# Two strips of 8 and 6 slots instead of 7 and 7 in an iterated convolution kernel

## The diff under test

The cut between the strips becomes a constant of 8. `h` then has strips of 8 and 6 slots, the ratio of 8 and 7. Buffers and banks that had one size for both strips are sized for the larger, or are laid out over all 14 slots and cut per strip; each of the last stage's tiles has the size of its strip (448 columns for A, 336 for B, both 392 before). The number of instructions and their order stay.

```diff
-H_CUT = (0, SLOTS // 2, SLOTS)
-R_CUT = (0, SLOTS // 2, R_SLOTS)
-H_STRIP = SLOTS // 2
-R_STRIP = R_SLOTS - SLOTS // 2
+CUT = 8
+H_CUT = (0, CUT, SLOTS)
+R_CUT = (0, CUT, R_SLOTS)
+H_MOST = max(CUT, SLOTS - CUT)
+R_MOST = max(CUT, R_SLOTS - CUT)
...
-    y_dram = nc.dram_tensor("y_scratch", (STRIPS, 128, GROUPS, H_STRIP * W), f32, kind="Internal").ap()
+    y_dram = nc.dram_tensor("y_scratch", (128, GROUPS, SLOTS * W), f32, kind="Internal").ap()
...
-        m_n, m_y = sb("m_n", [C, STRIPS, 4, MT]), sb("m_y", [C, STRIPS, 4, MT])
+        m_n, m_y = sb("m_n", [C, 4, SLOTS * W]), sb("m_y", [C, 4, SLOTS * W])
...
         def conv_bank(s, g):
-            return bank(GROUPS * s + g, H_STRIP)
+            return bank(GROUPS * s + g, h_size(s))
...
+        def mlp_size(t):
+            return h_size(t // 4) * W
+
+        def mlp_tile(buffer, t):
+            s, j = divmod(t, 4)
+            return buffer[:, j, H_CUT[s] * W:H_CUT[s + 1] * W]
...
             def channel_sum(it, s):
                 pe.wait_ge(usum_ready, it * STRIPS + s + 1)
-                ones_sum(sum_bank(s, H_STRIP), [usum[:, h_slots(s), :]]).then_inc(chan_done, 1)
+                ones_sum(sum_bank(s, h_size(s)), [usum[:, h_slots(s), :]]).then_inc(chan_done, 1)
...
                 for c in range(HT):
                     last = pe.matmul(hidden_bank(t, c), w1_sb[:, 128 * c:128 * (c + 1)],
-                                     m_n[:, t // 4, t % 4, :], start=True, stop=True)
+                                     mlp_tile(m_n, t), start=True, stop=True)
```

More of the change, by code:

```diff
@@ L38 @@
 HT = HID // 128
-MT = H_STRIP * W
+MT = H_MOST * W
 MLP_TILES = STRIPS * 4
@@ L58, in build_nnmf_block @@
     AX = mybir.AxisListType
-    y_dram = nc.dram_tensor("y_scratch", (STRIPS, 128, GROUPS, H_STRIP * W), f32, kind="Internal").ap()
-    n_dram = nc.dram_tensor("n_scratch", (STRIPS, 128, GROUPS, H_STRIP * W), f32, kind="Internal").ap()
+    y_dram = nc.dram_tensor("y_scratch", (128, GROUPS, SLOTS * W), f32, kind="Internal").ap()
+    n_dram = nc.dram_tensor("n_scratch", (128, GROUPS, SLOTS * W), f32, kind="Internal").ap()
     x_q = x.rearrange("(g c) (k j) w -> j c g k w", g=GROUPS, j=4)
@@ L90, in build_nnmf_block @@
         r_odd = sb("r_odd", [128, GROUPS, SLOTS, WP])
-        seed = sb("seed", [128, STRIPS, SEEDS, R_STRIP, W])
-        xseed = sb("xseed", [128, STRIPS, SEEDS, R_STRIP, W])
+        seed = sb("seed", [128, STRIPS, SEEDS, R_MOST, W])
+        xseed = sb("xseed", [128, STRIPS, SEEDS, R_MOST, W])
         usum = sb("usum", [128, SLOTS, W])
@@ L95, in build_nnmf_block @@
         work = sb("work", [128, R_SLOTS, W])
-        square = sb("square", [128, PLANES, R_STRIP, W])
+        square = sb("square", [128, PLANES, R_MOST, W])
         wt_t = sb("wt_t", [128, 2, GROUPS, 3, 2, Q], f16)
@@ L109, in build_nnmf_block @@
         b2_sb = sb("b2_sb", [C, 1])
-        m_n, m_y = sb("m_n", [C, STRIPS, 4, MT]), sb("m_y", [C, STRIPS, 4, MT])
+        m_n, m_y = sb("m_n", [C, 4, SLOTS * W]), sb("m_y", [C, 4, SLOTS * W])
         m_hid = sb("m_hid", [128, 2, HT, MT])
-        m_out = sb("m_out", [C, MLP_TILES, MT])
+        m_out = sb("m_out", [C, 4, SLOTS * W])
         GUARDS = (EPS * R_SCALE, EPS * H_SCALE, EPS, LN1_EPS, LN2_EPS)
@@ L134, in deviation_bank @@
             return bank(GROUPS * s + GROUPS - 2, slots)
+        def mlp_size(t):
[3 more added lines that the diff above has]
+            return buffer[:, j, H_CUT[s] * W:H_CUT[s + 1] * W]
         def hidden_bank(t, c):
-            return ps[:, BANK * (HT * (t % 2) + c):BANK * (HT * (t % 2) + c) + MT]
+            first = BANK * (HT * (t % 2) + c)
+            return ps[:, first:first + mlp_size(t)]
         def out_bank(t):
-            return ps[0:C, BANK * (2 * HT + 1 - t % 2):BANK * (2 * HT + 1 - t % 2) + MT]
+            first = BANK * (2 * HT + 1 - t % 2)
+            return ps[0:C, first:first + mlp_size(t)]
         def h_slots(s):
@@ L146, in r_slots, with h_size @@
             return slice(R_CUT[s], R_CUT[s + 1])
+        def h_size(s):
+            return H_CUT[s + 1] - H_CUT[s]
         def r_size(s):
@@ L311, in store @@
                 sp.wait_ge(ready, count)
-                sp.dma_start(dram[s], planes[:, :, h_slots(s), :].rearrange("p g k w -> p g (k w)"))\
+                sp.dma_start(dram[:, :, H_CUT[s] * W:H_CUT[s + 1] * W],
+                             planes[:, :, h_slots(s), :].rearrange("p g k w -> p g (k w)"))\
                     .then_inc(signal[s], 16)
@@ L316, in load @@
                 sp.wait_ge(stored[s], 16)
-                sp.dma_start(sbuf[:, s, j, :], dram[s, Q * j:Q * j + CG].rearrange("c g x -> g c x"))\
+                sp.dma_start(mlp_tile(sbuf, 4 * s + j),
+                             dram[Q * j:Q * j + CG, :, H_CUT[s] * W:H_CUT[s + 1] * W].rearrange("c g x -> g c x"))\
                     .then_inc(signal[s][j], 16)
@@ L452, in y_mean @@
             def y_mean(s):
-                ones_sum(sum_bank(s, H_STRIP), [h_plane(s, g) for g in range(GROUPS)],
+                ones_sum(sum_bank(s, h_size(s)), [h_plane(s, g) for g in range(GROUPS)],
                          before_each=lambda g: pe.wait_ge(y_ready, s * GROUPS + g + 1)).then_inc(y_mean_done, 1)
@@ L498, in _ @@
                     conv(it, B, g, between=(lambda: channel_sum(it, A)) if g == 0 else None)
-            variance(LN_Y, A, H_STRIP)
+            variance(LN_Y, A, h_size(A))
             channel_sum(LAST, B)
             y_mean(B)
-            variance(LN_Y, B, H_STRIP)
+            variance(LN_Y, B, h_size(B))
             pe.wait_ge(params_in, 16 * N_PARAM_DMA)
@@ L532, in project @@
                 for c in range(HT):
-                    last = pe.matmul(out_bank(t), w2_sb[:, c, :], m_hid[:, t % 2, c, :], start=c == 0, stop=c == HT - 1)
+                    last = pe.matmul(out_bank(t), w2_sb[:, c, :], m_hid[:, t % 2, c, 0:mlp_size(t)], start=c == 0, stop=c == HT - 1)
                 last.then_inc(mlp_done, 1)
@@ L619, in sum_seed @@
                 act.wait_ge(chan_done, it * STRIPS + s + 1)
-                norm_seed(s, H_STRIP, G_H)
+                norm_seed(s, h_size(s), G_H)
             def high_part(it, s, g):
@@ L657, in y_seed @@
             def y_seed(s):
-                squares(LN_Y, s, H_STRIP, n_plane)
-                deviation_seed(LN_Y, s, H_STRIP, G_LN2)
+                squares(LN_Y, s, h_size(s), n_plane)
+                deviation_seed(LN_Y, s, h_size(s), G_LN2)
             y_seed(A)
@@ L670, in store_out @@
                 act.dma_start(out_q[t % 4, :, h_slots(t // 4), :],
-                              m_out[:, t, :].rearrange("c (k w) -> c k w", w=W)).then_inc(out_stored, 16)
+                              mlp_tile(m_out, t).rearrange("c (k w) -> c k w", w=W)).then_inc(out_stored, 16)
             for t in range(MLP_TILES):
@@ L679, in _ @@
                 for c in range(HT):
-                    last = act.activation(m_hid[:, t % 2, c, :], hidden_bank(t, c), ACT.Gelu, bias=b1_sb[:, c:c + 1])
+                    last = act.activation(m_hid[:, t % 2, c, 0:mlp_size(t)], hidden_bank(t, c), ACT.Gelu, bias=b1_sb[:, c:c + 1])
                 last.then_inc(gelu_done, 1)
@@ L825, in channel_inverse @@
             def channel_inverse(it, s):
-                inverse(norm_seed_rank(it, s), s, H_STRIP, EPS * H_SCALE)
+                inverse(norm_seed_rank(it, s), s, h_size(s), EPS * H_SCALE)
             def normalise(it, s, g):
-                dve.scalar_tensor_tensor(h_plane(s, g), h_plane(s, g), H_SCALE, norm_strip(norm, s, H_STRIP),
+                dve.scalar_tensor_tensor(h_plane(s, g), h_plane(s, g), H_SCALE, norm_strip(norm, s, h_size(s)),
                                          ALU.mult, ALU.mult).then_inc(h_ready, 1)
@@ L934, in _ @@
             product(LAST, B, 2)
-            centre(LN_Y, A, H_STRIP, y_mean_done, h_plane, n_plane)
+            centre(LN_Y, A, h_size(A), y_mean_done, h_plane, n_plane)
             product(LAST, B, 3)
             channel_total(LAST, B)
-            scale_to_unit(Y_SEEDS[A], A, H_STRIP, LN2_EPS, n_plane)
+            scale_to_unit(Y_SEEDS[A], A, h_size(A), LN2_EPS, n_plane)
             channel_inverse(LAST, B)
@@ L943, in _ @@
                 residual(B, g)
-            centre(LN_Y, B, H_STRIP, y_mean_done, h_plane, n_plane)
-            scale_to_unit(Y_SEEDS[B], B, H_STRIP, LN2_EPS, n_plane)
+            centre(LN_Y, B, h_size(B), y_mean_done, h_plane, n_plane)
+            scale_to_unit(Y_SEEDS[B], B, h_size(B), LN2_EPS, n_plane)
             for t in range(MLP_TILES):
@@ L949, in _ @@
                 dve.wait_ge(mlp_done, t + 1)
-                dve.scalar_tensor_tensor(m_out[:, t, :], out_bank(t), b2_sb[:, 0:1], m_y[:, t // 4, t % 4, :],
+                dve.scalar_tensor_tensor(mlp_tile(m_out, t), out_bank(t), b2_sb[:, 0:1], mlp_tile(m_y, t),
                                          ALU.add, ALU.add).then_inc(out_ready, 1)
```

## The program it belongs to

```python
# x: (8, 96, 56, 56) f32; 4 groups of 24 channels, 3x3 kernels, padding 1, EPS 1e-12
x_norm = relu(layernorm_cf(x, ln1_w, ln1_b))
w = abs(w_nnmf); w = w / (w.sum(axis=(1, 2, 3), keepdims=True) + EPS)
xx = x_norm / (x_norm.sum(axis=1, keepdims=True) + EPS)
h = full(1 / 96)
for i in range(25):
    recon = conv_transpose2d(h, w, padding, groups)
    ratio = xx / (recon + EPS)
    h = h * conv2d(ratio, w, padding, groups)
    h = h / (h.sum(axis=1, keepdims=True) + EPS)
x = x + h
xl = transpose(x, (0, 2, 3, 1))
m = layernorm_last(xl, ln2_w, ln2_b)
m = gelu(m @ w1 + b1, approximate=False) @ w2 + b2      # 96 -> 384 -> 96
return transpose(xl + m, (0, 3, 1, 2))
```

## The kernel as it stood

| | before |
|---|---|
| time, median of 3 | 1138.92 us |
| span of the profiled execution | 1137.0 us |
| span of the cores | 1132.1 to 1137.5 us |
| PE (TensorE matmul) busy | 936.7 us, 82% |
| DVE (VectorE) busy | 921.7 us, 81% |
| ACT (ScalarE) busy | 555.5 us, 49% |
| POOL (GpSimd) busy | 389.9 us, 34% |
| chain that ended last | DVE 58%, PE 20%, ACT 13%, issue 8%, DMA 1% |

### Profiler output for the unedited kernel

One profiled execution on the slowest core, in us unless ns is written; L12 is line 12 of the kernel. 1 busy time (PEld: TensorE's weight loads), 2 busy tenths in 40 slices (PEclk: granted clock), 3 DMA queues, 4 the chain that ended last, 5 costly groups with the idle time before them and its releaser, 6 DMA issues.

```text
span 1137.0 us, 16831 instructions; the slowest of 8 cores (1132.1 to 1137.5 us)
## 1 busy us (share of the span) xinstructions
PE 936.7 (82%) x6276; PEld 434.9 (38%) x6276; DVE 921.7 (81%) x1725; ACT 555.5 (49%) x1039; POOL 389.9 (34%) x382
## 2 busy tenths in 40 slices
PE   1797888887888788789789888888888988887977
PEld 0443333333334344344344344344334433343333
DVE  9679779878877977977987887797797798789651
ACT  2555446346445445544634644554554463464452
POOL 7133333234324324324323433432433442343200
PEclk8899998999999999999999989989989989989989
DMA  4010011000000000000000000000000000000142
GB/s 56 1 32 15 19 32 27 7 22 21 1 22 21 1 21 22 11 10 22 22 1 21 22 1 22 21 8 15 21 14 8 22 21 1 22 21 1 49 137 76
DMA packets 32978, 25.18 MB, mean 22 GB/s; under 512 B 19472, under 2 KB 32800, under 8 KB 32896
## 3 DMA queue, kind: packets, MB, share of 16 engines
q1 hardware_dynamic: 27008, 22.50, 8.2%
q10 hardware_dynamic: 5504, 1.20, 0.5%
q0 software_dynamic: 384, 0.40, 0.3%
HBM read 5.20 MB, written 4.42 MB: 8 GB/s over the span
## 4 chain that ended last, share of the span: by engine, by line
DVE 58%; PE 20%; ACT 13%; issue 8%; DMA 1%; POOL 0%; DVEq 0%; ACTq 0%
PE ps L435 14%; DVE h_odd L836 11%; DVE h_odd L835 11%; DVE h_even L848 8%; DVE h L829 8%; DVE h L817 4%; PE ps L400 4%; ACT r_odd L614 4%; ACT seed L548 3%; DVE norm L762 3%; DVE r_even L812 2%; DVE ps L761 2%; ACT r_odd L613 2%; DVE ps L805 2%; ACT seed L551 1%
## 5 line engine op out<-in xcount | busy, mean ns | idle before, releaser
L418 PE MATMUL ps<-h_odd,wt_t 128*64 128x392 f16 (+1 forms) x1800 | 409.1, 381 | 82.5 <-DVE h_odd L836 82.0
L435 PE MATMUL ps<-r_even,wt_c 128*64 128x392 f32 x1200 | 415.3, 495 | 22.1 <-ACT r_odd L614 22.1
L435 PE MATMUL ps<-r_odd,wt_c 128*64 128x392 f32 x1200 | 416.7, 496 | 0.0
L418 PE MATMUL ps<-h_even,wt_t 128*64 128x392 f16 (+1 forms) x1800 | 409.1, 381 | 0.0
L361 POOL TENSOR_TENSOR xseed<-xn,seed 128x392 f32<-128x392 f32 x200 | 217.3, 1093 | 381.3 <-ACT seed L551 371.3
L418 PEld LDWEIGHTS ps<-h_odd,wt_t 128*64 128x64 f16 x1800 | 203.4, 119 | 288.1 <-DVE h_odd L836 148.6
L435 PEld LDWEIGHTS ps<-r_even,wt_c 128*64 128x64 f32 x1200 | 153.2, 135 | 255.7 <-issue 232.7
L625 ACT ACTIVATE h_even<-h 128x392 f16<-128x392 f32 x192 | 99.3, 531 | 269.8 <-DVE h L829 269.8
L418 PEld LDWEIGHTS ps<-h_even,wt_t 128*64 128x64 f16 x1800 | 203.5, 120 | 1.0
L817 DVE TENSOR_TENSOR h<-h,ps 128x392 f32<-128x392 f32 x200 | 111.4, 558 | 109.0 <-PE ps L435 108.9
L435 PEld LDWEIGHTS ps<-r_odd,wt_c 128*64 128x64 f32 x1200 | 153.2, 135 | 0.0
(11 more groups left out here) (77 smaller groups left out, 586.5 us busy)
## 6 DMA issues: line engine op xcount, KB each, us to landing
r_odd<-r_even SPq DMA_DIRECT2D x75, 101.5 KB, 2.1
r_odd<-r_even SPq DMA_DIRECT2D x75, 87.0 KB, 2.1
y_scratch<-h SPq DMA_DIRECT2D x2, 784.0 KB, 8.6
n_scratch<-xn SPq DMA_DIRECT2D x2, 784.0 KB, 5.4
x_res<-in_x_dram SPq DMA_DIRECT2D x16, 73.5 KB
m_n<-n_scratch SPq DMA_DIRECT2D x8, 147.0 KB
m_y<-y_scratch SPq DMA_DIRECT2D x8, 147.0 KB
out_dram<-m_out ACTq DMA_DIRECT2D x8, 147.0 KB, 3.0
```

The costliest lines, as they stand in the source:

```text
L418: last = pe.matmul(dst[tile:tile + 64], wt_t[:, w_part, g, kx, :, :] .rearrange("p a b -> p (a b)"), src[:, g, h_part, a:e, col:col + W], ...
L435: last = pe.matmul(dst[tile:tile + 64], wt_c[:, g, kx, :, :].rearrange("p a b -> p (a b)"), src[:, g, a:e, kx:kx + W], start=kx == 0, stop ...
```

## Timing with the edit

Change in run time: +1.1%.

The kernel with strips of 8 and 6 takes 1150.51 us (median of four runs) beside 1140.26 us for the kernel before in the same comparison (four runs), 10.3 us or 0.9% more. The ratio of the two with its 95% interval is 1.0114 (1.0072 to 1.0156); it takes in a run of 1161.42 us in which core 0 alone took 1159.6 us and the other seven 1142.0 to 1148.7 us. The profiled execution spans 1148.5 us on its slowest core.

What follows compares the result with a forecast made beforehand. The prediction took a 41.4 us iteration to be mostly a relay through VectorE, ScalarE and TensorE. It summed 1138.9 + 8 (24 iterations) - 3.5 (end) + 0.3 (start) to about 1143.5 us, range 1133 to 1153.

Steps and rivals of the forecast that it cites:

- the 24 iterations: Steady part of the kernel: each iteration grows by 0.35 us, 8 us in all.
- the start: Before the iterations, where strip A leads: A's longer operations cost about 0.3 us.
- the end: Last stage, waiting for strip B's data: A's longer tiles hide in that wait, B's work shrinks, 3.5 us less.
- the stretch in which VectorE works almost without a gap: From B's first product to B's first ratio: about fourteen operations grow, fourteen shrink, nothing gained.
- The convolutions of A and what stands behind them: TensorE's four convolutions grow 1.1 us, nearly offset by vanished waits and ScalarE's gain; work behind them grows about 0.4 us.
- B's four smaller tiles: Last stage on TensorE: B's four tiles, 3.95 us each, shrink by a seventh, saving 2.2 us.
- B's smaller layer norm, store and load: Last stage: strip B's layer norm, store and load give 1.3 us more gain.
- B's shorter way into the next iteration: Rival: with ScalarE's shorter B jobs, convolutions start 0.3 us earlier, iteration even, 1135 us; faster by over 0.3% given 0.20.

## Looking back

### Why the prediction missed

The kernel with strips of 8 and 6 took 1150.5 us beside 1140.3 us, 10.3 us more. The forecast was 1143.5 us beside 1138.9, so slower and within the range, but it made of it less than half of what it was. It was added up from three sums: 8 us more for the 24 iterations, 0.3 us more for the start and 3.5 us less for the end. Measured were 19.9 us more, 11.3 us less and 2.6 us more, so two of the three had the wrong sign, and it is luck that the total lay within the range.

**The main cause of the loss: VectorE's copies and GpSimd.** The forecast said that the stretch in which VectorE works almost without a gap gains and loses nothing, since some fourteen of its operations grow and fourteen shrink. This is the step that failed. It counted sizes and took VectorE's copies of `h` between the two shifted layouts for what they cost alone. Six or seven of the twenty copies in an iteration already took 0.6 to 1.3 us instead of 0.27 or 0.36 in the trace of before, each beside an operation of GpSimd, and a shift of the order by tenths of a microsecond made them meet GpSimd more often, seven or eight of twenty: the 480 copies took 270.9 us in place of 254.1, +16.8 us on the page, of 19.9 us that the 24 iterations lost (41.00 to 41.82 us each). The forecast also took the iteration for 41.4 us; it lasted 40.5 or 41.4 us, as the last copy of B came ahead of GpSimd's multiplication or behind it. With GpSimd made to wait until two of the copies were through, nothing else changed, the copies took 241.6 us, an iteration 40.66 us and the kernel 1125.2 us, less than before the change. With GpSimd's multiplications cut short in both versions, which leaves out work, the strips of 8 and 6 were even the quicker ones, 38.7 against 39.0 us an iteration. The loss is thus for the most part one of who comes first. The sizes' own share, as an estimate, is what VectorE's waits show over the eight cores: 0.54 us more an iteration for TensorE's products and 0.31 us less for GpSimd's multiplications, about 0.2 of the 0.83 us. The Trainium skill, "SBUF — State Buffer", section "Who interferes with whom", says of a VectorE instruction in a two-port mode, which a copy can enter, and a GpSimd instruction that whoever issues first gets a shared pair of ports for the whole instruction and the other fully blocks. The traces of the iterations agree: 0.36 us where the copy came first, 1.19 us where it did not. At the start of the kernel the recorded order does not tell the winner: in before VectorE's scaling of the weights began 0.06 to 0.07 us ahead of GpSimd's first clear on all eight cores and was the one that waited.

**The convolutions of A and what stands behind them.** The forecast gave 0.35 us an iteration to the longer convolutions, channel sum, logarithm and exponential, after the waits in front of the convolutions had vanished. On one core, from the pair of ratios behind the last copy of B to the total of A it took 0.18 us more (12.09 to 12.27 us), and from there to A's inverse 0.13 us more (2.88 to 3.01 us), 0.31 us together. Of TensorE's three waits for ScalarE's copies one is left, of 0.47 us. This step held in kind and about in size.

**The start.** The forecast gave it +0.3 us for A's longer operations; it gained 11.3 us. VectorE's clear of strip B is a slot shorter, the scaling of the weights behind it began at 9.21 us and not 9.45, and so came ahead of GpSimd's row of clears, which begins at 9.45 us: it took 0.38 us instead of 12.12. With a clear of 0.30 us put in front of it the changed kernel took 1160.9 us; with 0.4 us of clears moved behind it the kernel before took 1129.5 us. The 12.12 us stood in the trace of before; the forecast priced the start by A's and B's sizes and left its stalls out.

**The last stage.** The forecast said 3.5 us less: 2.2 us for B's four smaller tiles and 1.3 us for B's smaller layer norm, store and load, an estimate with no row behind it. It took 2.6 us more, though the tiles did what was said: steps of 3.39 us and not 3.95. Timelines of the queue that stores and loads, before and after:

```profile
1092.94 0.91 SPq L312 DMA_DIRECT2D y_scratch<-h  x1
1100.15 0.54 SPq L312 DMA_DIRECT2D n_scratch<-xn  x1
1107.59 2.67 SPq L317 DMA_DIRECT2D m_n<-n_scratch  x4
```

```profile
1107.13 0.62 SPq L325 DMA_DIRECT2D y_scratch<-h  x1
1111.98 0.54 SPq L325 DMA_DIRECT2D n_scratch<-xn  x1
1122.09 2.59 SPq L331 DMA_DIRECT2D m_n<-n_scratch  x4
```

Counted from the last total of A on these two cores (1061.82 and 1073.39 us; their ends took 72.3 and 71.8 us), B's second store went out at 38.3 and 38.6 us, but its data were back for the loads at 45.8 and 48.7 us: 7.4 us after the store in before, 10.1 in after. In the mean over the eight cores the loads went out at 45.4 and 48.9 us. B's first store, of `h + x`, stands right ahead in the same queue, and it went out at 31.1 and 33.7 us, as it waits behind strip A's larger stores and loads. The forecast took B's smaller size off a path that goes through A's transfers. That these queued stores hold each other back is read from the traces only; no run tried it.

The other part is the clock. TensorE came out of its wait with a granted clock of 0.50 on the slowest cores of both versions (in after six multiplications of 336 columns took 3.73 us, and 1.86 us later at 1.00). In before it took 8.9 us from there to B's first output on the two cores that stayed at full clock, 10.6 us on the four with 3.4 us at the half, and 11.6 and 12.0 us on the other two. In after all eight cores had 5.1 to 6.8 us at the half and took 10.8 to 11.6 us; in the run with the two waits on GpSimd, which has the same sizes, the two cores at full clock took 8.3 us. By these rows, as an estimate, the clock cost 1.6 us in before and 2.9 in after, about half of the 2.6 us. In after TensorE had waited 4.5 to 5.6 us for B's data, in before 2.7 to 5.0 us. That the sizes and not the layout did it is shown: the new layout with even strips needed 70.1 us for this part, beside 69.7 in before and 72.3 in after.

**The other side.** The forecast named one rival, that B's shorter way into the next iteration evens it out and only the end's gain is left, 1135 us. It did not occur: the iteration lost 0.83 us and the end gained nothing. The strongest term in that direction was the start, which nobody had in the sum.

### What to carry to other kernels

Where VectorE and GpSimd both work, look in the trace for one form of instruction with two durations, and ask what GpSimd does beside the long one. A change of sizes reshuffles these meetings, so cost it by them and not by columns alone; a wait on the engine with slack, placed so that the busy engine comes first, took 25 us off the changed kernel here, and a VectorE operation that starts just before a long row of GpSimd work may gain or lose that whole row. When a whole came out near the forecast, cut it into start, steady part and end before believing it.

### What the runs showed of the hardware

A VectorE operation of 0.3 us that lost to GpSimd did not wait for one instruction but for a whole row without gaps: from 9.45 to 21.57 us beside sixteen clears, the two longest of 2.7 us each. Which of the two wins can differ between cores of one execution of one kernel. With the clear put in front of the scaling, it won on two cores (start at 9.52 us, GpSimd's row at 9.58) and lost on six (9.59 us, GpSimd's row at 9.44), and the cores differ by 11.8 us in the mean. The recorded starts do not always tell: in the kernel of 7 and 7 with GpSimd's multiplication made short, the scaling began at 9.44 us and the row of clears 0.06 to 0.07 us later on every core, and one core took 0.31 us, the other seven 12.1.

A lower clock went with a shorter iteration. Two iterations of the kernel before on one core, busy times of TensorE, its weight loads, VectorE, ScalarE and GpSimd, and then TensorE's granted clock, the share of the DMA engines and GB/s:

```profile
118.50:159.90 41.40, 33.05 (x246) 15.03 (x244) 35.00 (x65) 20.46 (x38) 14.78 (x14) 1.00 0.10 22
159.90:200.40 40.50, 35.19 (x246) 16.09 (x244) 34.10 (x65) 20.57 (x38) 14.73 (x14) 0.92 0.10 23
```

With the clock at full speed all along the iteration took 41.4 us; with a part of it at half, which gives 0.92 in the mean, 40.5 us. Over all eight cores the 89 iterations in which the last copy of B came first (40.5 to 40.9 us) all had a mean of 0.92; of the 103 others 95 had 0.96 or 1.00, and eight had 0.92 as well and took 41.5 us. A reading that fits, though no run tried it, is that TensorE's transposed convolutions are late at the lower clock, the seeds of ScalarE and the multiplication of GpSimd with them, and VectorE's copy finds the way free: VectorE was busy 34.10 us and not 35.00.
